# The adapter sum of VectorE, moved to the place ahead of the correlation products, one group later

## The diff under test

The adapter sum leaves `top_lags`, where it stood ahead of the reciprocal that `wd` needs. It now stands in `step`, behind the low halves of the weights and ahead of the correlation products, and adds the adapter of the step before: adapter n-1 in step n, for n from 1 to 15, and the last one, 15, in step 16. The operation and its operands are the same.

```diff
-                    def top_lags(b, g, convert, adapter):
+                    def top_lags(b, g, convert):
...
                         if convert:
                             weights_rest(*convert, 1)
-                        if adapter:
-                            add_adapter(*adapter)
                         dve.wait_ge(z_ok, 4 * m + 4)
...
                     def step(b, g, lead, convert, first=False):
                         w_rest(b, g)
+                        if first or not convert and later(b, g):
+                            add_adapter(*ahead(b, g, -1))
                         if lead:
                             corr_products(*ahead(b, g, 1))
...
                         if lead:
-                            top_lags(*ahead(b, g, 1), (b, g) if convert else None, None if convert else (b, g))
+                            top_lags(*ahead(b, g, 1), (b, g) if convert else None)
...
-                    top_lags(0, 0, None, None)
+                    top_lags(0, 0, None)
```

## The computation

```python
def _autocorrelation(Q, K, V):            # Q = layernorm(x), K = V = ctx; per channel
    qf, kf = jnp.fft.fft(q, axis=2), jnp.fft.fft(k, axis=2)
    corr = jnp.fft.ifft(qf * jnp.conj(kf), axis=2).real
    w, idx = jax.lax.top_k(corr.transpose(0, 1, 3, 2), topk)      # topk = 12 of 512 lags
    w = jax.nn.softmax(w, axis=-1)
    for i in range(topk):
        g = jnp.minimum(idx[:, :, None, :, i] + pos, L - 1)
        out = out + w[:, :, None, :, i] * jnp.take_along_axis(v, g, axis=2)
...
A_eff = jnp.einsum('bn,nri->bri', gate, lora_A)     # 16 adapters, one gate row for each of 8 batch rows
B_eff = jnp.einsum('bn,nor->bor', gate, lora_B)
...
x = x + _L0_xattn_ref(_layernorm(x), ctx_4096, ctx_4096)
x = x + _L0_ffn_ref(_layernorm(x), gate, kernel, bias, lora_A, lora_B, lora_A_shared, lora_B_shared)
```

## The kernel as it stood

| | |
|---|---|
| median of 3 runs | 3123.63 us (3122.5 to 3125.64) |
| the profiled execution, its own time | 3122.51 us |
| its span | 3120.7 us |
| TensorE matmul, busy | 3026.3 us (97%) |
| VectorE, busy | 2096.3 us (67%) |
| GpSimd, busy | 1675.8 us (54%) |
| ScalarE, busy | 1117.4 us (36%) |

### One profiled run, no edit

How to read it: one execution, slowest core, us unless ns; L and a number is a source line. 1 busy time by engine, 2 the same in 40 slices (tenths; PEclk the granted TensorE clock), 3 DMA queues, 4 the chain that set the end, 5 groups by cost and what they waited for, 6 DMA issues and landing times. The chain is left out here.

```text
span 3120.7 us, 37959 instructions
## 1 busy us (share of the span) xinstructions
PE 3026.3 (97%) x14387; PEld 1640.3 (53%) x14387; DVE 2096.3 (67%) x2741; ACT 1117.4 (36%) x1696; POOL 1675.8 (54%) x753
## 2 busy tenths in 40 slices
PE   5999999999999999999977999999999999999999
PEld 3656565665656566665643444444444444444444
DVE  6899898999989999999994445444444444344321
ACT  4666665666656666555521111110111011011100
POOL 4888898988978898988852221221221122112210
PEclk8999999999999999999998999999999999999999
DMA  6334444343444534334159444345343534444321
GB/s 231 130 117 157 140 147 163 111 169 132 149 152 148 171 136 169 125 129 157 66 195 262 153 131 128 114 133 154 99 132 121 148 104 133 149 112 134 94 76 41
DMA packets 280787, 430.26 MB, mean 138 GB/s; under 512 B 147440, under 2 KB 163952, under 8 KB 265072
## 3 DMA queue, kind: packets, MB, share of 16 engines
q1 hardware_dynamic: 145456, 394.43, 36.3%
q10 hardware_dynamic: 135168, 33.57, 6.0%
HBM read 308.15 MB, written 86.25 MB: 126 GB/s over the span
## 5 line engine op out<-in xcount | busy, mean ns | idle before, releaser
L1418 PE MATMUL ps<-w_hi,h_hi 128*128 128x512 f16 x2048 | 777.3, 380 | 1.8 <-DMA h_lo<-h 1.8
L1419 PE MATMUL ps<-w_lo,h_hi 128*128 128x512 f16 x2048 | 777.0, 379 | 0.0
L1420 PE MATMUL ps<-w_hi,h_lo 128*128 128x512 f16 x2048 | 776.9, 379 | 0.0
L1292 POOL TENSOR_TENSOR xt<-xt,vl 128x2048 f32<-128x2048 f32 x31 | 139.7, 4505 | 896.0 <-DMA xt<-x_scratch 658.8
L877 PE MATMUL ps<-op,it 128*128 128x512 f32 x1024 | 447.3, 595 | 12.8 <-DVE op L1023 12.8
L802 PE MATMUL ps<-wt,fp 128*128 128x512 f16 x1536 | 338.3, 380 | 1.4 <-DVE wt L990 1.4
L1418 PEld LDWEIGHTS ps<-w_hi,h_hi 128*128 128x128 f16 x2048 | 200.7, 98 | 249.2 <-issue 17.5
L1420 PEld LDWEIGHTS ps<-w_hi,h_lo 128*128 128x128 f16 x2048 | 200.5, 98 | 242.1 <-issue 0.8
L877 PEld LDWEIGHTS ps<-op,it 128*128 128x128 f32 x1024 | 195.1, 191 | 247.3 <-issue 230.8
L1419 PEld LDWEIGHTS ps<-w_lo,h_hi 128*128 128x128 f16 x2048 | 200.6, 98 | 231.4 <-issue 0.8
L802 PEld LDWEIGHTS ps<-wt,fp 128*128 128x128 f16 x1536 | 150.6, 98 | 183.9 <-issue 2.0
(11 more groups left out here) (190 smaller groups left out, 5706.4 us busy)
## 6 DMA issues: line engine op xcount, KB each, us to landing
sg<-lora_ab SPq DMA_DIRECT2D x112, 512.0 KB, 4.6
xv<-x SPq DMA_DIRECT2D x33, 1024.0 KB, 5.2
cg<-ctx SPq DMA_DIRECT2D x32, 1024.0 KB, 5.1
x_scratch<-xv SPq DMA_DIRECT2D x32, 1024.0 KB, 6.5
xt<-x_scratch SPq DMA_DIRECT2D x32, 1024.0 KB, 5.0
out<-xt SPq DMA_DIRECT2D x32, 1024.0 KB, 3.9
xg<-x SPq DMA_DIRECT2D x30, 1024.0 KB, 8.4
xrow<-x SPq DMA_DIRECT2D x24, 1024.0 KB, 6.1
```

The costliest lines, as they stand in the source:

```text
L1292: nc.gpsimd.tensor_tensor(xt[:, k, :], xt[:, k, :], vl[:, :], ALU.add).then_inc(vl_ok, 1)
L1418: nc.tensor.matmul(ps[:, c, :], h_hi[k][:, i, :], w_hi[c][:, i, :], start=(i == 0), stop=False)
L1419: nc.tensor.matmul(ps[:, c, :], h_hi[k][:, i, :], w_lo[c][:, i, :], start=False, stop=False)
L1420: last = nc.tensor.matmul(ps[:, c, :], h_lo[k][:, i, :], w_hi[c][:, i, :], start=False, stop=(i == KT - 1))
```

## Measured

Change in run time: -0.31%.

| | before | changed |
|---|---|---|
| median | 3122.89 us (7 runs, 3120.44 to 3125.64) | 3113.08 us (7 runs, 3112.09 to 3116.41) |
| ratio, 95% interval | | 0.9969 (0.9959 to 0.9979) |
| span of the profiled execution | 3120.7 us | 3110.3 us |
| VectorE, busy | 2096.3 us | 2080.9 us |
| GpSimd, busy | 1675.8 us | 1659.6 us |

A forecast was written before the change was run, and what follows sets the result against it. The prediction took TensorE to set the pace in the sixteen groups; 3123.6 us less 3.5 (wait for wd) and 1.0 (weight table's maximum) gave 3119.1 us, predicted as 3119.0, range 3114.0 to 3123.0.

The forecast's parts named there:

- The new place is free: Between wt's low halves and the correlation products, GpSimd idle: sum under 2.92 us, nearer 1.85; a microsecond's delay meets slack.
- the way to a slower kernel: Sum keeps 2.92 us, VectorE gains nothing; TensorE's correlation waits some 0.5 us in 15 groups: 3131 us; slower 0.07.
- The wait for wd: At TensorE's transposes of the weights: waits of 3.5 us over 11 groups should vanish, saving 3.5 us.
- TensorE's wait for the weight table's maximum: TensorE's single 1.8 us wait for VectorE's maximum: it comes earlier, but after adding TensorE's output, saving 1 us.

The follow-up runs named there:

- the second: The changed kernel itself, unaltered, measured once more against the kernel before: 3111.86 us (5 runs), ratio 0.9964.

## Afterwards

### Why the prediction was right in its direction and too small in its sum

The main cause is the one forecast: the adapter sum stood in VectorE's unbroken run ahead of wd (the weights that TensorE transposes next), made wd late, and TensorE waited for it. With the sum out of that run the wait is gone and 14 steps take 683.38 instead of 689.52 us. With the sums cut to 8 columns in the old place, where the instruction took 1.86 instead of 2.92 us, the same steps take 683.38 us too, and with the old place lengthened by 3.36 us a step grows by the full excess over a slack of 2.2 to 2.5 us, and by 1.7 us more where TensorE's clock fell behind the wait. So it is the run's length that counts. What failed is the forecast's sum: it took the price of the wait from idle times and left out what the last sum and the last step would bring. It also gave the greatest chance, 0.60, to a change within 0.2%; the measured one is 0.31%.

- **The new place is free: right.** A sum of less than 2.92 us, nearer 1.85 us, was forecast there; it took 1.27 us in most steps, and the even products behind it still waited 2.71 us for TensorE. Put behind the products, where GpSimd works, it was free in the groups as well, though it held GpSimd's sum up by 0.93 us. The wait of 0.5 us in each of 15 groups that was named as the way to a slower kernel did not come.
- **The wait for wd: the mechanism right, the size wrong.** The prediction took 3.5 us from the waits that the profile lists for TensorE. The groups gave 6.1 us. A step with a wait of 0.30 us became shorter by 0.51 us: TensorE's output started 14.19 us before the transposes in the kernel before (706.63 to 720.82 us) and 13.73 us in the changed one (702.76 to 716.49 us), while the output is drawn as 13.89 us long in both. The listed wait counts from the modelled end of the last matmul, and without a wait the next one starts 0.16 us before that end; the last 0.05 us come from the transposes, which took 1.91 instead of 1.97 us. The length of a step, 49.33 us against the 48.86 us of every fourth step, whose sum took only 1.85 us, would have given nearly the right size before the change was made.
- **The passage from step 15 to 18: missed.** Here the adapters end and the first pieces of the weight matrix are loaded. One microsecond was forecast, from TensorE's wait for the weight table's maximum; that wait fell from 1.8 to 1.0 us, nearly as forecast. The gain was 3.4 us, because behind it stands a chain that the prediction did not follow; its list of waits ended at 890 us, and TensorE's largest wait, 5.6 us, ended at 894 us. The store of the output lands, the residual and then the first weights are loaded, ScalarE converts them, and only then turns the row for TensorE's correlation, which waited these 5.6 us. In the changed kernel the store went out 0.9 us sooner within the passage and landed in 5.4 instead of 7.5 us, so the correlation waited 3.5 us; behind the shorter wait it took 8.73 instead of 9.13 us, with a granted clock of 0.68 instead of 0.60 in its first 5 us. Part of the landing is spread (up to 0.8 us of the gain), and that the store lands sooner because the load ahead of it is further off is likely and not shown by a run of its own. With the last sum alone moved the passage took 154.93 us, with the last sum alone put back 157.49 us, against 158.32 us before and 154.91 us changed.
- **The last step, from the even products of step 30 to those of step 31: not forecast.** It became 1.5 us shorter in both profiles of the changed kernel and in no other kernel, although no instruction differs there: the granted clock was low (0.57) in the output, where a wait absorbs it, and full in the weight spectra, where it was 0.53 before. Why it falls there was not found, so it stays open whether and how the change brings these 1.5 us about.

Together 6.1, 3.4 and 1.5 us make 11 us; the medians differ by 9.8 us in the first comparison and by 11.7 us in the second. Of this the forecast 4.6 us held the 3.5 us of listed waits in the groups and 1.0 us of the passage.

### What to carry to other kernels

Read the price of a late producer from the length of a period with the wait and of one without it, not from the idle time alone: where matmuls overlap, the idle time shows only part (0.30 of 0.51 us here). If some periods of the same loop are shorter, look for what is shorter in them; it is an experiment that the kernel has made already. And when work leaves a run, follow at each passage between stages who waits for the run's last product, loads that queue behind a store included.

### What the runs showed of the hardware

The same multiply-add over 1024 columns took 1.27 us beside an idle GpSimd and 2.92 us beside a working one, and over 8 columns it still took 1.86 us there. So the extra time, about 1.7 us, hardly depends on the columns: VectorE stands until GpSimd's instruction is through. In the kernel with the sums cut to 8 columns it began at 709.64 us and ended at 711.50 us; GpSimd's instruction had begun at 709.12 us, took 2.35 us and ended at 711.47 us. In every fourth step, where GpSimd's instruction was nearer its end, 8 columns took 0.77 to 0.79 us and 1024 columns 1.85 us. Where the sum came first, as with the sum put behind the correlation products (726.35 us against 726.58 us), it kept its 1.28 us, and GpSimd's sum took 0.93 us longer. The Trainium skill, "SBUF — State Buffer", section "SBUF: two separate sides", says that where a VectorE instruction with two SBUF inputs, as this one has, meets a GpSimd instruction that reads SBUF, the one that starts first holds their shared ports for the whole instruction and "the other fully blocks". The traces agree, with the starts and durations above.

Two waits of TensorE of the same length, 3.57 and 3.55 us in the kernel with one more multiply-add ahead of the sum, had different prices behind them: after one the granted clock stayed 1.00 and the 16 transposes took 1.97 us, after the other it was 0.66 in the next 5 us (a mean of its two levels, 1.2 and 2.4 GHz, which the rows show as 0.50 and 1.00) and they took 3.25 us, and the step was 1.7 us longer. In that kernel the clock fell behind nine of 14 such waits of 1.9 to 3.8 us, once behind a wait of 2.5 us. Waits of 0.3 to 0.5 us in the kernel before left it at 1.00.
